# Merged head, 16-column router products and relocated weight statistics in a quantised attention and mixture kernel

### What does this kernel compute?

```
x = x + attn(cond(x, session, L0_cond_weights), scales_*, qw_*)
x = x + ffn(cond2(x, ids, counts, lens, W_sess, b_sess, W2, b2), W_base, b_base, W_router, A, B)

cond:  W = weights[condition];  einsum('bct,bcd->bdt', x, W)            # 32 x (64x64) by 64x1024
attn:  q, k, v = h @ ((qw - 8) * scales per 128 rows); rope; softmax(q k' / sqrt(128), causal) v; @ dequantised qw_o
       # 2048 tokens in 32 sequences of 64, 32 heads, 8 key/value heads, head size 128, width 1024
cond2: h = gelu(einsum('bct,bch->bht', x * mask, W_sess[ids]) + b);  (h @ W2 + b2) * mask
ffn:   base = xf @ W_base.T + b_base;  logits = xf @ W_router.T         # 8 experts
       top 2 of logits, softmax of the two; lora = ((xf @ A) * gate) @ B * 2;  base + lora
```

### What was edited?

Three things are done. Only chunk 0 is conditioned ahead of the 24 rounds, and each round then holds one of the 24 blocks of the other chunks on all three engines, with four banks for them in place of seven; the maxima of chunks 2 and 3, the first weights' preparation and the rotations lie at fixed rounds. Of the maxima of W_base four are taken in rounds 20 to 23 and the others, with those of A and the small weights, at the ends of the steps of the first group; W_base has five staging places. In the router the high part of x meets the high and low parts of the router weights in one product of 16 columns, and VectorE adds the two sums.

```diff
-        wb_stage = [work[:, 2048:3072], work[:, 4608:5632]]
+        cb_odd32 = wts[:, OUT_END:CB_END].bitcast(f32)
+        wb_stage = [work[:, 2048:3072], work[:, 0:1024], work[:, 1024:2048], cb_odd32[:, 0:1024], cb_odd32[:, 1024:2048]]
+        a_stage = wb_stage[3]
...
-        cond_banks = [pj[0], pj[1], ex, cx[0], cx[1], sa, sbk]
+        cond_first = [pj[0], pj[1], ex, cx[0], cx[1], sa, sbk, cx[0]]
+        cond_later = [cx[1], sa, sbk, cx[0]]
         def cond_bank(n):
-            return cond_banks[n % len(cond_banks)]
+            return cond_first[n] if n < KT else cond_later[n % 4]
...
             for k in range(WB_STATS):
-                if k >= 2:
-                    sp.wait_ge(S["wb_read"], k - 1)
-                sp.dma_start(wb_stage[k % 2], w_base_t[P * k:P * (k + 1), :]).then_inc(wb_in[k % 2], 16)
+                if k == 3:
+                    sp.wait_ge(S["int_ready"], INT_PIECES)
+                if k >= 5:
+                    sp.wait_ge(S["wb_read"], k - 4)
+                sp.dma_start(wb_stage[k % 5], w_base_t[P * k:P * (k + 1), :]).then_inc(wb_in[k % 5], 16)
...
+            sp.wait_ge(S["wb_read"], WB_STATS + 1)
             with sp.Fori(1, NKV) as g:
...
+            def cond_lo(n):
+                c, k = n // KT, n % KT
+                t = slice(CH * c, CH * (c + 1))
+                dve.wait_ge(S["cond_hi"], n + 1)
+                dve.scalar_tensor_tensor(out=hid[:, 1, k, t], in0=cond_bank(n)[:, :], scalar=col(SH + c),
+                                         in1=hid[:, 0, k, t], op0=ALU.mult, op1=ALU.subtract).then_inc(S["cond_split"], 1)
...
+            def wb_max(k):
+                dve.wait_ge(wb_in[k % 5], 16 * (k // 5 + 1))
+                absmax(wbmax[:, k:k + 1], wb_stage[k % 5]).then_inc(S["wb_read"], 1)
...
                 def first_out_scales(what, n):
                     out_scales(what, n)
                     if what == "end":
+                        wb_max(4)
+                        a_max()
+                def first_nothing(what, n):
+                    if what == "end":
+                        for k in range(5, WB_STATS):
+                            wb_max(k)
+                        wb_all()
+                def first_next_scales(what, n):
+                    next_scales(what, n)
+                    if what == "end":
+                        small_stats()
+                def first_next_values(what, n):
+                    next_values(what, n)
+                    if what == "end":
                         small_scales()
                         masks()
...
+            for r in range(ROUNDS):
+                if r == 8:
+                    dve.wait_ge(S["consts_in"], 64)
+                cond_lo(KT + r)
+                if r == 5:
+                    chunk_max(2)
+                    chunk_scale(2)
+                if r == 10:
+                    dequant_scale(0, 0)
+                    dequant_scale(0, 1)
+                    dequant_split(0, 0)
+                    dequant_split(0, 1)
+                if r == 13:
+                    chunk_max(3)
+                    chunk_scale(3)
+                if r in (8, 12, 16):
+                    first_rope(r // 4 - 2)
+                if r >= 20:
+                    wb_max(r - 20)
+            score_factors()
+            first_rope(3)
             dve.wait_ge(S["y_zero"], NC)
             group(0, first=True)
...
-            pe.wait_ge(S["consts_in"], 64)
-            pe.wait_ge(S["cond_split"], NC * KT)
+            for n in range(KT):
+                cond(n)
+            pe.wait_ge(S["cond_split"], KT)
             for r in range(ROUNDS):
                 for u, j in quanta(r):
                     quantum((0, 0), u, j)
+                cond(KT + r)
                 if r >= ROUNDS - CT:
                     value_block((0, 0), r - (ROUNDS - CT))
...
                 for k in range(KT):
-                    for lx, lw in PARTS:
-                        last = mm(lg_bank[:, NEXP * i:NEXP * (i + 1)], xpart(c, lx)[:, k, tokens], wrh[:, lw, k, :],
-                                  start=(k == 0 and (lx, lw) == (0, 0)), stop=(k == KT - 1 and (lx, lw) == (1, 0)))
+                    mm(mine.rearrange("p (l e) -> p l e", l=2), xpart(c, 0)[:, k, tokens], wrh[:, :, k, :], start=k == 0, stop=False)
+                    last = mm(mine[:, 0:NEXP], xpart(c, 1)[:, k, tokens], wrh[:, 0, k, :], start=False, stop=k == KT - 1)
```

More of the change, by code:

```diff
@@ L172, in build @@
         wc_in = [sem(f"wc_in{c}") for c in range(NC)]
-        wb_in = [sem("wb_in0"), sem("wb_in1")]
+        wb_in = [sem(f"wb_in{n}") for n in range(5)]
         wf_in = [sem("wf_in0"), sem("wf_in1")]
@@ L425, in _ @@
                     load_scales(0)
+                    for dst, src in ((cos_t, rope_cos), (sin_t, rope_sin), (mask_t, neg_mask), (id16, ident16)):
+                        sp.dma_start(dst[:, :], src).then_inc(S["consts_in"], 16)
+                if c < len(INT_BATCHES):
+                    load_first_ints(c)
+                if c == 1:
                     load_piece(0, 0)
                     load_piece(0, 1)
[L428 to L431, removed]
             load_out_scales(0)
@@ L436, in _ @@
             for k in range(WB_STATS):
-                if k >= 2:
-                    sp.wait_ge(S["wb_read"], k - 1)
-                sp.dma_start(wb_stage[k % 2], w_base_t[P * k:P * (k + 1), :]).then_inc(wb_in[k % 2], 16)
-            sp.wait_ge(S["wb_read"], WB_STATS - 1)
-            sp.dma_start(wb_stage[0].rearrange("p (k n) -> p k n", k=KT), a_t.rearrange("(k p) n -> p k n", p=P)).then_inc(S["a_in"], 16)
+                if k == 3:
[3 more added lines that the diff above has]
+                sp.dma_start(wb_stage[k % 5], w_base_t[P * k:P * (k + 1), :]).then_inc(wb_in[k % 5], 16)
+            sp.wait_ge(S["wb_read"], 4)
+            sp.dma_start(a_stage.rearrange("p (k n) -> p k n", k=KT), a_t.rearrange("(k p) n -> p k n", p=P)).then_inc(S["a_in"], 16)
             for dst, src in ((b2_t, b2.partition_broadcast(P)), (w2_t, w2), (bs_t, b_sess), (ids_t, ids_rep),
@@ L654, in _ @@
             chunk_scale(0)
[L655 to L675, removed]
+            def cond_lo(n):
[5 more added lines that the diff above has]
+            for n in range(KT):
+                cond_lo(n)
+            scales_inverted(0)
+            unit_ratios(0, 0, 3)
+            unit_ratios(0, 3, NU)
+            chunk_max(1)
+            chunk_scale(1)
             def score_factors():
@@ L691, in small_stats, with a_max, wb_all @@
                 absmax(stat[:, T_WS:T_WS + 1], ws_raw[:, 0:512])
-                absmax(stat[:, T_BS:T_BS + 1], ws_raw[:, 512:520])
+                absmax(stat[:, T_BS:T_BS + 1], ws_raw[:, 512:520]).then_inc(S["stat_c2"], 1)
+            def a_max():
                 dve.wait_ge(S["a_in"], 16)
-                absmax(stat[:, T_A:T_A + 1], wb_stage[0]).then_inc(S["stat_c2"], 1)
+                absmax(stat[:, T_A:T_A + 1], a_stage).then_inc(S["wb_read"], 1)
+            def wb_all():
+                dve.wait_ge(S["wb_read"], WB_STATS + 1)
+                dve.reduce_max(stat[:, T_WB:T_WB + 1], wbmax, X).then_inc(S["stat_wb"], 1)
             def small_scales():
@@ L932, in route_ranks @@
                 dve.wait_ge(S["lora_copied"], CT * (c + 1))
-                step_of(dve.tensor_scalar(lg, lg_bank[:, 32 * c:32 * (c + 1)].rearrange("p (t e) -> p t e", t=CT),
-                                          col(F_LG + c), None, ALU.mult))
+                sums = lg_bank[:, 64 * (c % 2):64 * (c % 2 + 1)].rearrange("p (t l e) -> p t l e", t=CT, l=2)
+                step_of(dve.tensor_scalar(lg, sums[:, :, 0, :], col(F_LG + c), None, ALU.mult))
+                step_of(dve.scalar_tensor_tensor(out=lg, in0=sums[:, :, 1, :], scalar=col(F_LG + c), in1=lg, op0=ALU.mult, op1=ALU.add))
                 dve.reduce_max(l1, lg, X)
@@ L972, in base_add @@
                                          op0=ALU.mult, op1=ALU.add).then_inc(S["result"], 1)
-            dve.wait_ge(S["consts_in"], 64)
             def step(p4, ahead, out4, between, pieces):
@@ L1170, in group @@
                     else:
-                        between = (first_out_scales if first else out_scales, nothing, next_scales, next_values)[c]
+                        between = ((first_out_scales, first_nothing, first_next_scales, first_next_values) if first
+                                   else (out_scales, nothing, next_scales, next_values))[c]
                     pieces = (wo_pieces, no_pieces, no_pieces if last else int_pieces, no_pieces if last else last_int_pieces)[c]
@@ L1176, in group, with first_rope @@
                         step((g, c), (g, c + 1) if c + 1 < NC else (g + 1, 0), None if first and c == 0 else (g, c - 1), between, pieces)
-            score_factors()
-            for u in range(NU - 1):
+            def first_rope(u):
                 rope_cos((0, 0), u)
@@ L1293, in _, with cond_high @@
                     load_cond(act, i, 1, c)
-            for c in range(NC):
```

(44 more changed lines are left out.)

### Where does the old version spend its time?

One profiled execution on the slowest core, in us unless ns is written; L12 is line 12 of the kernel. 1 busy time (PEld: TensorE's weight loads), 2 busy tenths in 40 slices (PEclk: granted clock), 3 DMA queues, 4 the chain that ended last, 5 costly groups with the idle time before them and its releaser, 6 DMA issues. The chain is left out here.

```text
span 1899.9 us, 38886 instructions
## 1 busy us (share of the span) xinstructions
PE 1725.7 (91%) x14314; PEld 933.9 (49%) x14314; DVE 1597.4 (84%) x2715; ACT 1405.1 (74%) x2372; POOL 60.1 (3%) x50
## 2 busy tenths in 40 slices
PE   3668999999999899989999999999999978999989
PEld 3424545555454455444544555455454545555544
DVE  5589999999899898989898999899999887856542
ACT  2557988888888889888888888888988875433410
POOL 0300000000000000000000000000000001111100
PEclk8789999999999999999999999999999999999999
DMA  7331030112101110201030102101112111100001
GB/s 214 101 88 46 12 68 18 30 35 46 47 1 56 25 46 2 79 3 46 2 78 14 35 23 57 34 15 38 43 50 85 67 57 56 68 23 34 23 34 45
DMA packets 118726, 87.66 MB, mean 46 GB/s; under 512 B 12012, under 2 KB 110708, under 8 KB 118516
## 3 DMA queue, kind: packets, MB, share of 16 engines
q1 hardware_dynamic: 117876, 84.76, 15.1%
q10 hardware_dynamic: 640, 0.13, 0.0%
HBM read 76.49 MB, written 8.39 MB: 45 GB/s over the span
## 5 line engine op out<-in xcount | busy, mean ns | idle before, releaser
L1316 ACT ACTIVATE pj<-pj,ratio 128x512 f32<-128x512 f32 x865 | 574.6, 682 | 122.0 <-PE pj L1650 116.2
L1648 PE MATMUL pj<-hid,wts 128*128 128x512 f16 x1024 | 393.1, 384 | 67.5 <-DVE pj L829 25.0
L1650 PE MATMUL pj<-hid,wts 128*128 128x512 f16 x1024 | 391.2, 382 | 0.0
L1325 ACT ACTIVATE sbk<-sbk,wts 128x512 f32<-128x512 f32 x384 | 261.2, 680 | 19.4 <-PE sbk L1717 14.2
L1325 ACT ACTIVATE sa<-sa,wts 128x512 f32<-128x512 f32 x384 | 260.5, 679 | 15.5 <-PE sa L1717 15.4
L1648 PEld LDWEIGHTS pj<-hid,wts 128*128 128x128 f16 x1024 | 100.0, 98 | 235.9 <-ACT pj L1316 68.8
L1660 PEld LDWEIGHTS tp<-wts,hid 128*128 128x128 f16 x3072 | 181.7, 98 | 32.5 <-issue 3.5
L1660 PE MATMUL tp<-wts,hid 128*128 128x128 f16 x3072 | 192.5, 219 | 0.5
L1650 PEld LDWEIGHTS pj<-hid,wts 128*128 128x128 f16 x1024 | 100.8, 98 | 78.0 <-issue 1.7
L729 DVE SCALAR_TENSOR_TENSOR work<-pj,ratio,cos_t 128x512 f32<-128x512 f32 x128 | 95.7, 747 | 44.9 <-PE pj L1650 35.8
L1316 ACT ACTIVATE ex<-ex,ratio 128x512 f32<-128x512 f32 x193 | 127.8, 662 | 4.0 <-PE ex L1650 1.4
(11 more groups left out here) (247 smaller groups left out, 3079.8 us busy)
## 6 DMA issues: line engine op xcount, KB each, us to landing
wts<-qo_d SPq DMA_DIRECT2D x64, 256.0 KB, 3.2
y<-x_d SPq DMA_DIRECT2D x7, 2048.0 KB, 8.0
wts<-qq_d SPq DMA_DIRECT2D x35, 256.0 KB, 3.2
int_even<-qq_d SPq DMA_DIRECT2D x29, 256.0 KB, 3.0
out_d<-y SPq DMA_DIRECT2D x11, 512.0 KB, 2.6
work<-qv_d SPq DMA_DIRECT2D x16, 256.0 KB, 7.3
work<-sv_d SPq DMA_DIRECT2D x16, 256.0 KB, 9.3
work<-wb_d SPq DMA_DIRECT2D x8, 512.0 KB, 4.2
```

The costliest lines, as they stand in the source:

```text
L1316: act.activation(unit_bank[u][:, :], unit_bank[u][:, :], ACT.Copy, scale=ratio[:, KT * u + j:KT * u + j + 1]).then_inc(u_scaled[u], 1)
L1325: act.activation(out_bank[t % 2][:, :], out_bank[t % 2][:, :], ACT.Copy, scale=o_ratio[:, REP * t + h:REP * t + h + 1]).then_inc(o_scaled[ ...
L1648: mm(bank[:, :], w_int[:, u, j, :], hid[:, 0, j, CH * c:CH * (c + 1)], start=j == 0, stop=False, skip_group_check=True)
L1650: mm(bank[:, :], w_int[:, u, j, :], hid[:, 1, j, CH * c:CH * (c + 1)], start=False, stop=True, skip_group_check=True).then_inc(u_done[u], 1)
```

### What were the times without the change?

| | |
|---|---|
| time, median of 3 (lowest to highest) | 1900.43 us (1898.98 to 1901.28) |
| the profiled execution: its time, its span | 1901.97 us, 1899.9 us |
| busy in the span: TensorE, VectorE, ScalarE | 1725.7, 1597.4, 1405.1 us |
| first fortieth slices, tenths busy: PE / DVE / ACT | 3668999 / 5589999 / 2557988 |
| stretch 0 to 50 us: PE, DVE, ACT busy | 20.26, 29.99, 12.18 us |
| stretch 50 to 80 us: PE, DVE, ACT busy | 19.09, 18.27, 14.62 us |
| stretch 80 to 100 us: PE, DVE, ACT busy | 14.30, 10.56, 13.81 us |
| stretch 120 to 140 us: PE, DVE, ACT busy | 9.03, 12.71, 6.82 us |
| stretch 160 to 180 us: PE, DVE, ACT busy | 16.31, 19.46, 14.56 us |
| stretch 1700 to 1750 us: PE, DVE, ACT busy | 49.88, 32.93, 18.29 us |
| one conditioning block on PE, ACT, DVE | 1.06, 0.69, 0.75 us |
| one 128x512 rescale on ACT; one maximum over 128x4096 on DVE | 0.66; 4.42 us |
| one value block on PE (24 products) | 1.34 us |

### What was expected?

The prediction took the head's serial parts, with no engine full, and chunk 3's late weights as the bound. It summed 1900.4 - 32 (head) + 7 (steps) - 3 (router) to about 1872 us, 8 in 10 between 1861 and 1884.

### What happened to the run time?

Change in run time: -1.0%.

The changed kernel takes 1879.04 us (median of 4, 1878.54 to 1879.78) where the kernel before takes 1899.70 us (median of 4, 1897.39 to 1901.28): a ratio of 0.9895, 95% interval 0.9884 to 0.9906, or 20.7 us less. The time lies in the predicted range, 7 us above its likeliest case. The profiled execution took 1879.18 us, with a span of 1877.1 us.

What follows compares the result with a forecast made beforehand.

Steps and rivals of the forecast that it cites:

- likeliest case: Whole kernel: the forecast time of about 1872 us.
- What bounds the head: Head: parts run one after another, no engine full; only rounds 16 to 23 must follow chunk 3's late weights.
- The head's saving, 32 us: Head: with merged rounds the first step starts near 97 us in place of 128.89, 32 us less.
- 73 us for round 16: Head: round 16 starts at about 73 us, after VectorE's work in rounds 8 to 15.
- 24 us behind it: Head from round 16: TensorE about 18 us; last low part, one maximum, factors and one rotation about 6 us.
- The estimate of VectorE's work: Rounds 8 to 15: eight low parts, two rotations, the maximum and the preparation, about 21 us.
- The steps take back 7 us: Ends of steps: maxima moved onto busy VectorE cost about 7 us, all of it charged.
- The router saves 3 us: Tail, TensorE full: a third less of the router products' time over 16 tiles saves about 3 us.
- The slower side: Merged rounds: VectorE blocks stop TensorE and ScalarE, head ends near 128 us, about 1906 us; chance of slower 0.03.

### Why was the prediction right, and where its sum was off?

The kernel became 20.7 us faster (ratio 0.9895, 0.9884 to 0.9906), and the main cause is the merged head. With the head merged and the remaining statistics put back ahead of the first step, the kernel took 1875.15 us (ratio 0.9877, 0.9858 to 0.9897): the merging has the whole gain without that move. With the conditioning of all chunks put back ahead of the projection rounds, and all else as changed, it took 1889.50 us (ratio 0.9960, 0.9945 to 0.9974) and started its first step's first rotation at 116.17 us instead of 105.65 us: without the merging 10.5 to 12 us are gone. The statistics' move saves time only with the old head, 12.7 us of which the steps take 5 us back; in the merged head it saves nothing. The router gives 2.4 us.

**What bounds the head: right.** The prediction said that the head's parts run one after another with no engine full, and that only what follows chunk 3's weights must stay behind them. The weights were issued until 65.84 us after the change (68.67 before), and the step followed 40 us later in place of 60. Chunk 3's first block ran at 71.14 us (70.09 before), and what held round 16 back behind it was VectorE's own queue, as the sum had it.

**The head's saving, 32 us: mis-sized.** It measured 23.2 us, and this is the term of the sum that failed. The first step was put near 97 us, as 73 us for round 16 and 24 us behind it, and its rotation began at 105.65. Two terms were too small.

The first is round 16, whose low part VectorE began at 77.6 us. VectorE had the work that was counted, 21.2 busy us from 51.75 to 77.55 us, and began round 8 when the estimate has it, at 51.75 us against 73 - 21 = 52. What was put at nothing are its waits, 4.6 us, 3.08 us of them for ScalarE before round 12. In round 10 ScalarE had waited 3.05 us for VectorE to scale the value weights, and TensorE 4.54 us for ScalarE. This wait is only partly the scaling's doing: with the split of these weights one round later ScalarE waited 2.58 us for a load, and VectorE gained 1.2 us.

The second is what follows, 28.1 us in place of 24. In round 16's rotation a float16 copy of 0.43 us took 4.63 us, because GpSimd was clearing the accumulator from 75.11 to 85.59 us, and TensorE's clock was low behind it. The estimate of VectorE's work counted no such delay. With the clearing left out the copy took 0.43 us and the rotation of the first step began at 99.07 us; there the part from round 16's low part (77.9 us) on was 21.2 us, less than the 24 of the sum. So the 2 us between 99.07 and the estimate of 97 are two errors that partly cancel. In the kernel before the clearing was free: without it that kernel took 1898.37 us against 1897.86 us (ratio 1.0005, 0.9996 to 1.0015). A cost that had been off the path came onto it when the work was packed closer.

The Trainium skill, page "SBUF — State Buffer", section "SBUF: two separate sides", says that VectorE in a two-port mode and GpSimd share a pair of ports as an exclusive lock, held for the whole instruction. The trace agrees that VectorE is held: the copy, which started during the second clearing, ends at 85.87 us, when the three clearings end by 85.59 us, and float32 additions and products with two inputs beside the clearing keep their 0.69 and 0.74 us. That it waited into the third clearing, and not only for the one that was running, is this trace's finding.

**The clock.** In the changed kernel's trace TensorE waits 2.87 us after the long copy, and its next conditioning block then takes 2.08 us and a value block 2.77 us. In the trace with the router's old products, whose head is the same, these two take 1.16 and 1.50 us after a wait of 1.21 us. The granted clock from 86 to 92 us was 0.55 of full speed against 1.00, most of the stretch at its lower level of 1.2 GHz and not at 2.4 GHz. The two traces differ by 3.1 us in the head (106.31 against 103.19 us to the first value product's low part on VectorE, which marks the first step), 2.9 us of it after this wait. The prediction had no such term. The clock fell in the other trace as well, but earlier, to 0.50 from 80 to 82 us, while VectorE was held in its copy, and there it cost nothing; TensorE came to the wait later and so waited less. The length of the wait doesn't decide it: in the changed kernel the clock stayed full after one of 3.09 us at 77.52 us. What does wasn't found.

**The steps take back 7 us: right.** The first two groups took 5.6 us more than before. The test by itself: with the five large maxima (four of W_base and that of A) and the small ones put ahead of the first step, that step began 7.4 us later and the groups took 7.3 us less, for 6.9 us of work. VectorE, busy for 17.8 to 19.6 of 20 us there (120 to 200 us), has no room, so the work costs its length wherever it lies.

**The router saves 3 us: right in kind, 2.4 us in size.** Products per tile fell from 24 to 16 and their time from 0.61 to 0.42 us. The tail took 394.98 to 395.01 us in the three traces with 24 and 392.05 to 392.61 us in the five with 16. The whole time didn't show it: with the 24 products put back the kernel took 1875.75 us, less than the changed kernel and not more, and its trace was 3.1 us shorter in the head, with the clock as told, and 4.2 us shorter in the steps, for which no cause was found.

**The slower side: excluded.** The prediction's rival was that VectorE's long blocks, with four banks, would stretch the rounds until nothing was won. TensorE does stop in the rounds (4.54, 3.09 and 2.87 us), which costs part of the gain, not all.

Adding up by stretches of the two traces: -23.2 + 5.6 - 2.8 - 2.4 = -22.8 us of span (the profiled execution of the kernel before, 1901.97 us, lies 2.3 us above its median, so this is more than the 20.7 us between the medians). The -2.8 us fall in groups whose code is the same in both kernels. Traces of one code differ by as much there: without the clearing the kernel before took 1024.29 us against 1027.41 us with it. But the five variants of the changed kernel took 1021.9 to 1022.9 us, less than either, so whether a part of the -2.8 us is the change's, and what in the loop varies, stays open.

### What carries over to other kernels?

When phases are merged, read again what each engine does at the same time, not only what each has to do: an operation that was harmless beside an idle stretch (here GpSimd's clearing) can hold up another engine's short one by its own length. Work on an engine that is nearly full costs its length wherever it is put, so moving it is worth only the wait that it had. Where TensorE's clock falls can matter as much as whether it does: 3 us in one execution, nothing in another whose engines waited for VectorE at that moment. So a difference of 3 us in the whole time can come from code that the edit didn't touch; time a small change by the stretch it lives in. And undo each part of a change with the others left in place: here two moves shortened the same head, and with the merging made the other was worth nothing.

### What was not expected of the hardware?

- A 128x512 copy from float32 to float16 on VectorE: 0.43 us alone, 4.63 us beside GpSimd's clearing of 128x4096 float32 elements (3.58 us each, three in 10.48 us). A 128x4 scaling: 0.16 us alone, 0.98 and 2.17 us beside it. Operations with two tensor inputs beside the clearing kept their length (0.69 and 0.74 us), and so did a maximum over 128x1024 (1.21 us).
- The copy waited through the rest of the clearing of two chunks (from 81.24 to 85.59 us, more than one clearing of 3.58 us), so it didn't get its turn between two of them.
- The same instructions of the head took 103.19 or 106.31 us to the first mark. The clock fell after waits of 2.73, 2.87 and 3.55 us on TensorE and stayed full after waits of 3.08, 3.09 and 3.13 us at the same place in the rounds as the 3.55.
- The four times of a kernel can lie in two pairs: 1874.1, 1874.3, 1877.2 and 1877.3 us with the router's old products, 1869.0, 1869.5, 1873.9 and 1874.0 us without the clearing. The second kernel has no long copy, so the pairs don't need it; only one execution of each was traced, and the cause is open.
- A 16-column product costs about what an 8-column one does: 169 against 166 ns each, and 0.026 us between starts on average, for 24 with 8 columns (0.62 us) as for 16 of which every second one has 16 (0.42 us).
